# Layer 1 of a graph network: six tiles of gathered rows, a ring of 16 batches, 22 batches gathered beside the copy, and straight code

## The diff under test

`ends` has six tiles in place of four, `e_ring` 16 batches in place of 20, and 22 batches in place of 20 are gathered before the first scatter. Their pacing is spread over 64 quarter steps of TensorE's progress. 2.5 gathers in place of 2.75 stand behind each group of two scatters. The loops of VectorE, ScalarE and TensorE become straight code.

```diff
-    RING1 = 20
-    NE = 4
+    RING1 = 16
+    NE = 6
     LEAD0 = 28
     AHEAD0 = 16
-    LEAD1 = 20
+    LEAD1 = 22
...
-            QUADS = (NB - 1) // NE - 1
...
+                STEPS = 4 * (LEAD1 - NE)
+                PAIRS = W * (LEAD1 - 2)
+
                 def pace(b, n):
                     if b == 1 and n == 0:
                         pool.wait_ge(ends_in[0], 16 * 2 * W)
-                    elif b == 2:
-                        if n == 0:
-                            pool.wait_ge(ends_in[1], 16 * 2 * W)
-                        elif n < 6:
-                            pool.wait_ge(turned, n)
+                    elif b == 2 and n == 0:
+                        pool.wait_ge(ends_in[1], 16 * 2 * W)
+                    elif b >= 2:
+                        step = (W * (b - 2) + n // 2) * STEPS // PAIRS
+                        c, k = step // 4, step % 4
+                        if k < 2:
+                            pool.wait_ge(mm1_done, KH * c + 2 * k + 2)
                         else:
-                            pool.wait_ge(mm1_done, 1)
-                    elif b >= 3:
-                        if n < 4:
-                            pool.wait_ge(mm1_done, KH * (b - 3) + 2 + n)
-                        else:
-                            pool.wait_ge(mm2_done, GROUPS * (b - 3) + n // 2 - 1)
+                            pool.wait_ge(mm2_done, GROUPS * c + k - 1)
...
                 left = 2 * W * (NB - LEAD1)
                 for c in range(GROUPS * NB):
                     scatter(c // GROUPS, c % GROUPS)
-                    for n in range(min(left, 11 * c // 4), min(left, 11 * (c + 1) // 4)):
+                    for n in range(min(left, 5 * c // 2), min(left, 5 * (c + 1) // 2)):
                         gather(LEAD1 + n // (2 * W), n % (2 * W))
                     scatter_end(c // GROUPS, c % GROUPS)
...
-                step(*whole(0))
-                with dve.Fori(0, QUADS) as i:
-                    for n in range(1, NE + 1):
-                        step(NE * i + n, 2 * i + n // 2, n % 2, n % NE, i + n // NE)
-                for b in range(NE * QUADS + 1, NB):
+                for b in range(NB):
                     step(*whole(b), last=b == NB - 1, second=b < NB - 2)
```

## The computation

```python
h = jnp.maximum(_layernorm(x, axis=-1), 0.0)
x = x + _L0_gnn_ref(h, src, dst, edge_weight, deg_isqrt[:, None], deg_isqrt[:, None])
h = jnp.maximum(_layernorm(x, axis=-1), 0.0)
x = x + _L1_gnn_ref(h, W1, b1, W2, b2, edge_index, 16)

def _L1_gnn_ref(x, W1, b1, W2, b2, nn_index, k):
    x_i, x_j = x[tgt], x[src]
    feat = jnp.concatenate([x_i, x_j - x_i], axis=-1)
    h = jax.nn.relu(feat @ W1 + b1)
    msg = h @ W2 + b2
    out = jax.ops.segment_sum(msg, tgt, num_segments=num_nodes)
    deg = jax.ops.segment_sum(jnp.ones((msg.shape[0], 1)), tgt, num_segments=num_nodes)
    return out / (deg + 1e-08)
```

## Baseline

| what | value |
|---|---|
| median of 3 runs | 2122.19 us (2121.31 to 2128.58) |
| profiled execution | 2127.77 us, its span 2125.6 us |
| PE / DVE / ACT / POOL busy | 1685.9 / 1470.8 / 1006.6 / 1272.0 us |
| gathers of layer 1, POOL L939 | x392, 398.9 us, first starts at 1003.7 us, last at 2034.3 us |
| scatters of layer 1, POOL L951 | x196, 321.5 us, first starts at 1394.8 us, last at 2115.3 us |
| transposes of gathered rows, PE L1250 | first starts at 1030.0 us, last at 2058.5 us |

### Its profile

How to read it: one execution, slowest core, us unless ns; L and a number is a source line. 1 busy time by engine, 2 the same in 40 slices (tenths; PEclk the granted TensorE clock), 3 DMA queues, 4 the chain that set the end, 5 groups by cost and what they waited for, 6 DMA issues and landing times.

```text
span 2125.6 us, 46204 instructions
## 1 busy us (share of the span) xinstructions
PE 1685.9 (79%) x13740; PEld 1478.3 (70%) x13740; DVE 1470.8 (69%) x5883; ACT 1006.6 (47%) x2064; POOL 1272.0 (60%) x1004
## 2 busy tenths in 40 slices
PE   4958788788855565650499999999999999999991
PEld 1237777678855554640389888888888888888881
DVE  6968898889965655640377777777766767777660
ACT  0014444445433232320366766667665656656561
POOL 2013333358878878875444333378888888888854
PEclk9979999999988787775699999999999999999996
DMA  7989999846665655654999999965555555555543
GB/s 242 317 290 322 323 324 332 276 101 109 111 103 91 98 94 97 98 72 72 333 328 330 336 331 331 335 143 97 95 93 92 98 91 98 92 92 97 93 65 39
DMA packets 140467, 376.43 MB, mean 177 GB/s; under 512 B 31391, under 2 KB 95656, under 8 KB 127528
## 3 DMA queue, kind: packets, MB, share of 16 engines
q0 software_dynamic: 84672, 128.51, 34.3%
q1 hardware_dynamic: 27452, 208.63, 27.6%
q10 hardware_dynamic: 28304, 38.85, 7.0%
HBM read 323.36 MB, written 258.12 MB: 274 GB/s over the span
## 4 chain that ended last, share of the span: by engine, by line
POOL 22%; DMA 13%; issue 12%; SPq 5%; ACT 0%; DVE 0%; POOLq 0%; ACTq 0%
POOL table_out L951 12%; DMA table_out<-x 11%; POOL ends L939 10%; SPq L926 5%; DMA table_out<-e_ring,e_targets_all 2%; ACT ends L1162 0%; DMA ends<-x,keys 0%; DVE e_moments L1013 0%; SPq L922 0%; ACT hid L1176 0%; DVE feat_lo L1080 0%; ACT feat_hi L1169 0%; ACT hid_hi L1179 0%; ACT e_ring L1194 0%; POOLq L949 0%
## 5 line engine op out<-in xcount | busy, mean ns | idle before, releaser
L939 POOL DMA_INDIRECT ends<-x,keys x392 | 398.9, 1018 | 309.5 <-PE ps_h L1263 107.4
L468 POOL DMA_INDIRECT x<-slots,targets_all x196 | 327.7, 1672 | 87.6 <-issue 56.4
L951 POOL DMA_INDIRECT table_out<-e_ring,e_targets_all x196 | 321.5, 1640 | 92.0 <-issue 55.8
L788 PE MATMUL ps_deg<-table,hot 128*128 128x128 bf16 x5488 | 329.5, 222 | 52.0 <-issue 26.5
L788 PEld LDWEIGHTS ps_deg<-table,hot 128*128 128x128 bf16 x5488 | 315.9, 99 | 61.5 <-issue 48.6
L453 POOL DMA_INDIRECT slots<-in_x,row_idx x196 | 210.2, 1072 | 239.7 <-DMA slots<-in_x,row_idx 170.2
L802 PE MATMUL ps_sum<-msg_hi,same 128*128 128x260 f32 x784 | 158.7, 334 | 207.1 <-issue 200.4
L1263 PE MATMUL ps_h<-feat_hi,w_hi 128*128 128x512 f32 x784 | 314.5, 401 | 10.4 <-DVE feat_lo L1080 5.3
L1263 PE MATMUL ps_h<-feat_lo,w_hi 128*128 128x512 f32 x784 | 310.3, 396 | 0.0
L1263 PE MATMUL ps_h<-feat_hi,w_lo 128*128 128x512 f32 x784 | 310.3, 396 | 0.0
L802 PEld LDWEIGHTS ps_sum<-msg_hi,same 128*128 128x128 f32 x784 | 135.2, 237 | 213.2 <-issue 213.2
(11 more groups left out here) (141 smaller groups left out, 3420.4 us busy)
## 6 DMA issues: line engine op xcount, KB each, us to landing
table_out<-x SPq DMA_DIRECT2D x400, 252.0 KB
x<-in_x SPq DMA_DIRECT2D x400, 250.0 KB
hi_row<-hi_rows ACTq DMA_DIRECT2D x49, 256.0 KB
src_row<-src_rows ACTq DMA_DIRECT2D x49, 256.0 KB
dst_row<-dst_rows ACTq DMA_DIRECT2D x49, 256.0 KB
ends<-x,keys POOLq DMA_INDIRECT x392
slots<-in_x,row_idx POOLq DMA_INDIRECT x196
x<-slots,targets_all POOLq DMA_INDIRECT x196
```

The source lines that it names most:

```text
L468: pool.indirect_dma_start(out=x1_d, out_offset=bass.IndirectOffsetOnAxis(ap=targets_all[:, b, j:j + 1], axis=0), in_=slots[:, b % SLOTS, j ...
L788: last = nc.tensor.matmul(ps_deg[q][k][:, j * P:(j + 1) * P], hot[:, c, k, j * P:(j + 1) * P], table[:, c, part, :], start=(c == 0 and par ...
L939: pool.indirect_dma_start(out=ends[b % NE][:, n, :], out_offset=None, in_=x1_d, in_offset=bass.IndirectOffsetOnAxis(ap=keys[:, 1 - end, at ...
L951: pool.indirect_dma_start(out=out, out_offset=bass.IndirectOffsetOnAxis(ap=e_targets_all[:, b, j:j + 1], axis=0), in_=e_ring[:, b % RING1, ...
```

## Forecast, written ahead of the run

Layer 1 was taken as bound by the copy's DMA, then by GpSimd's queue of scatters and gathers. 2122 - 23 (queue) + 7 (copy) - 0, rounded with a little loss, gave 2108 us, range 2096 to 2122.

## Measured

The edit saved 0.81% of the run time.

The changed kernel took 2106.88 us (median of 4 runs, 2103.89 to 2108.9) against 2124.55 us (2121.31 to 2128.58) for the kernel before: ratio 0.9919, 95% interval 0.9896 to 0.9943. Run once more later it gave 0.9912 (0.989 to 0.9934). The span of the profiled execution fell from 2125.6 to 2102.0 us; 5.8 us of that lie ahead of layer 1, in code that is the same, since the first copy piece of the layer is issued at 997.1 us in place of 1002.9. The rest is layer 1.

A forecast was written before the change was run, and what follows sets the result against it.

The forecast's parts named there:

- Its main mechanism: Layer 1 behind the copy: GpSimd's queue of scatters and gathers sets the end, 695 in place of 721 us before the allowance.
- the 7 us that earlier gathers were to cost the copy: Layer 1's copy: 16 gathers (2.1 MB) move in front of its end, costing 6 to 7 us at 332 GB/s.
- The size of the queue's gain: GpSimd's queue from first scatter to last: 695 in place of 721 us, 3 us allowed back, 23 us gained.
- the 7.21 us of a group with gathers: GpSimd's queue: a group loses a quarter of a 1.32 us gather, from 7.54 to 7.21 us; 87 take 627 us.
- allowance: GpSimd's queue: 3 us given back for groups that, with only two gathers, wait for landing.
- The gate of TensorE: Before the first scatter: TensorE's gate on the last early gather opens one batch, about 20 us, earlier; copy alone starts scatters.
- batch 3 as a possible stall: Early gathers beside the copy: later pacing may stall batch 3, off the path since 20.4 us a batch suffices.
- Straight code: Loops of layer 1: takes a few branches off engines that don't set the end; 0 in the sum.
- The ring of 16 places: ScalarE stalls on batch 16 until batch 0 is scattered, some 12 to 18 us, off the path.
- The outcome that the prediction feared most: Straight code fetched through full DMA engines: TensorE over 35 us behind, compute ends last, about 2128 us; slower 0.07.

The follow-up runs named there:

- run 45: No run number: 45 counts gathers in the changed kernel's second run, nothing altered against the changed kernel; 2110.23 us, ratio 0.9912.

## Review

### Why the prediction was right, and where its steps missed

The prediction, 2108 us in a range of 2096 to 2122, held: 2106.88 us was measured. Its main mechanism was right: the queue of scatters and gathers behind the copy sets the end, and it becomes shorter. That it came within 2 us is luck in part. The queue gained 5 us less than forecast and the 7 us that earlier gathers were to cost the copy mostly stayed away, so two misses cancelled; and the forecast started from 2122 us, where four runs of the kernel before have a median of 2124.55. It forecast 14 us less and 17.7 were measured.

**The main cause.** From the first scatter to the last, GpSimd needs 702.6 us in place of 720.5 us, and these 18 us are the gain (the median fell by 17.7). It scatters 98 groups of two tiles and waits for each to land, and the gathers that are left stand behind the groups. Counted in the traces from one group's start to the next, a group without gathers takes 6.3 to 6.4 us on average, of which it issues only 3.8; with two gathers 6.6 to 6.7 us; with three 7.9 to 8.0 us. Two gathers fill the idle time and cost 0.3 us together, the third costs its full length of 1.3 us. A group with three gathers and one with two, from the changed kernel's trace:

```profile
1500.03 1.62 POOL L949 DMA_INDIRECT table_out<-e_ring,e_targets_all  x1 [0.30 <-issue]
1501.95 1.59 POOL L949 DMA_INDIRECT table_out<-e_ring,e_targets_all  x1 [0.30 <-issue]
1503.85 1.02 POOL L937 DMA_INDIRECT ends<-x,keys  x1 [0.30 <-issue]
1505.17 0.98 POOL L937 DMA_INDIRECT ends<-x,keys  x1 [0.30 <-issue]
1506.46 0.95 POOL L937 DMA_INDIRECT ends<-x,keys  x1 [0.30 <-issue]
1507.71 1.62 POOL L949 DMA_INDIRECT table_out<-e_ring,e_targets_all  x1 [0.30 <-issue]
...
1523.37 1.63 POOL L949 DMA_INDIRECT table_out<-e_ring,e_targets_all  x1 [0.30 <-issue]
1525.30 1.59 POOL L949 DMA_INDIRECT table_out<-e_ring,e_targets_all  x1 [0.31 <-issue]
1527.19 1.02 POOL L937 DMA_INDIRECT ends<-x,keys  x1 [0.30 <-issue]
1528.52 0.98 POOL L937 DMA_INDIRECT ends<-x,keys  x1 [0.30 <-issue]
1529.81 1.62 POOL L949 DMA_INDIRECT table_out<-e_ring,e_targets_all  x1 [0.30 <-issue]
```

Before, 63 groups carried three gathers and 21 carried two; now 43 carry three and 43 two. Twenty third gathers fewer, at 1.3 us, are 26 us; that the groups with gathers became 0.1 us dearer takes 8 or 9 back. In sums, the groups with gathers take 636.4 us in place of 640.8, the bare ones 66.2 in place of 79.7.

**Fewer gathers and the lower rate** can be told apart in the kernel with six tiles. With 20 batches ahead and 2.75 gathers a group the stretch is 725.5 us; with 22 ahead and 2.75 it is 720.7 us, 5 us less, which the later start takes back (the kernel takes 0.9995 of the time before, as against 0.9992); with 22 ahead and 2.5 it is 702.6 us, another 18 us less. The lower rate with 20 batches ahead was not run. An estimate speaks against it: 232 gathers would fill 93 groups, at 7.25 us 674 us, and in seven of the eight traces the last batch is written to the ring 50 us behind the last gather (2034.3 to 2084.3 us in the kernel before), so the last scatter would start some 725 us or more after the first, where it was 720.5 us before. So by this estimate the larger lead is what lets the rate be lowered.

**The size of the queue's gain** was forecast at 23 us (698 of 721) and is 18. The step that missed is the 7.21 us of a group with gathers, allowance included 7.24: it takes 7.31. In the kernel before with the lead and the rate alone, four tiles and a starved TensorE, it takes 7.25 and the stretch is 697.4 us, as forecast. With six tiles, 2.5 and 2.75 gathers a group alike, the groups take 0.06 to 0.1 us more. Between 1450 and 1950 us the mean gather on GpSimd takes 1.05 us (180.49 us for 172, the changed kernel's second run) against 1.02 us with four tiles (175.20 us for 172, lead and rate as changed), while VectorE is busy for 371 us in place of 336. That makes 0.08 us for 2.5 gathers, over 87 groups 7 us: the better fed compute engines go with a dearer queue.

The traces show which gathers became dearer: those that start while VectorE runs `hid_lo<-hid,hid_hi` or `out_lo<-out_sum,out_hi`, two instructions that read two tiles in SBUF. Start us, us, in the changed kernel's second run:

```profile
1457.64 0.69 DVE L1073 TENSOR_TENSOR hid_lo<-hid,hid_hi 128x512 fp32r<-128x512 f32 x1 [0.35 <-ACT hid_hi L1173]
1457.69 1.54 POOL L937 DMA_INDIRECT ends<-x,keys  x1 [0.30 <-issue]
...
1595.35 0.69 DVE L1073 TENSOR_TENSOR hid_lo<-hid,hid_hi 128x512 fp32r<-128x512 f32 x1 [0.48 <-ACT hid_hi L1173]
1595.52 1.43 POOL L937 DMA_INDIRECT ends<-x,keys  x1 [0.30 <-issue]
```

Both gathers end 0.9 us after the VectorE instruction does. In the stretch from 1450 to 1950 us of this run 45 gathers start so and take 1.23 us on average, the other 126 take 1.00 us; with four tiles, lead and rate as changed, 30 take 1.15 and 141 take 1.00 us. That is the whole difference between the two means. The Trainium skill, "GPSIMD Engine Reference", section "Specifications", says that GpSimd shares its SBUF interfaces with VectorE and contends with its instructions that have two SBUF inputs. The traces agree, with these numbers. No run took the VectorE instructions away, so this is read from rows and not tested by a change.

**The 7 us that the 16 earlier gathers cost the copy** were plausible as a cost and wrong as a term of the sum. In the runs made beside each other, the copy's last piece was issued after 380.3 to 380.8 us where 20 batches were gathered beside it, and after 384.9 to 387.4 us where 22 were: 6 us more, in three traces of each. The two traces taken first go the other way (384.9 us with 20, 374.6 us with 22), so the size of this cost is not firm. The step that missed is another: the prediction read the copy as what held the first scatter before the change, and it was not. The chain of waits names the copy, but that was done at 1392.84 us, 2 us ahead of the scatter; GpSimd had waited until 1391.95 us for TensorE's batch 16, issued its last two gathers, and scattered 0.30 us behind the second without a wait:

```profile
1393.57 0.94 POOL L939 DMA_INDIRECT ends<-x,keys  x1 [0.30 <-issue]
```

In the kernel before with straight code it was the same. The new kernel trades this gate for a slightly later copy. The first scatter came at 391.7 us in place of 391.9, and at 396.0 in a second run: between nothing and 4 us in place of 7.

**The gate of TensorE** was said to open one batch, about 20 us, earlier, so that the copy alone starts the scatters. It opened at 389.2 us, where the batch it waits for would have been done at about 371: TensorE lost about 20 us to late rows of batches 2 to 4, for which VectorE waited 11.2, 5.8 and 3.2 us. The prediction had named batch 3 as a possible stall and forgot it in this step. With the old early pacing put back the gate opens at 371.8 us, and the time stays at 0.9917, since the copy then holds the first scatter at 393.0 us. So the stall is off the path, as was said, though by the copy's length and not by a margin of 20 us.

**Six tiles, straight code, the ring.** Straight code was put at nothing and brought 0.999 (0.998 to 1.0). The ring of 16 places was to stall ScalarE for 12 to 18 us on batch 16; between 1380 and 1440 us its longest wait is 2.6 us, for VectorE, and TensorE is busy for all 60 us from 1390 to 1450 us. With the old early pacing, where TensorE had not lost its 20 us, it is busy for all of these 60 us as well. Six tiles were right as an enabler: with four (and the old ring, pacing and loops), the same lead and rate start the scatters 44 us late and make the kernel 0.75% slower. The outcome that the prediction feared most, TensorE so far behind that it ends last, didn't come: the last ring place is written at 2073.8 us, the last scatter starts at 2091.3.

### What to carry to other kernels

Where a queue waits for each of its transfers to land, cheap work behind a transfer is free up to the landing time and costs its full length beyond it: count the bare places and the overfull ones, and spread the work evenly before trying to have less of it. Here 16 gathers fewer shortened the queue by 5 us at the old rate, and the later start took them back; the lower rate was worth another 18 us. A lower rate has a price elsewhere, here in rows to be fetched ahead and tiles to hold them: look for what opens the gate ahead of the queue, and check which of two events, nearly at the same time, really holds it.

### What the runs showed of the hardware

- An indirect scatter of two tiles that adds into the output holds the next group until 2.4 to 3.2 us after the issue of its last instruction has ended, in single cases 4.0 to 4.5 us, even where nothing else is in the queue. The Trainium skill, "DMA: Bandwidth & Descriptors", section "Anatomy of one DMA — SWDGE (gpsimd) path", gives a DMA a fixed cost of about 2 us, mostly until the last write is confirmed; the wait in these traces is somewhat longer than that.
- The same gather of 128 rows took GpSimd 1.01 to 1.03 us on average in the three kernels with four tiles, where VectorE was busy for 336 to 354 of 500 us, and 1.04 to 1.06 us in the five traces with six tiles, where it was busy for 362 to 377 us. In all eight traces the gathers that start while VectorE runs `hid_lo` or `out_lo`, with two inputs in SBUF, take 1.10 to 1.23 us on average, the others 0.99 to 1.00 us.
- The copy of 102 MB took up to 3.4% more or less between traces with the same code up to that point: its last piece was issued after 374.6, 384.9 and 387.4 us.
- Unrolling three engines' code, 0.92 MB of instructions in place of 0.25, changed the time by 0.1% (ratio 0.998 to 1.0), even beside a copy at a DMA share of 0.99.
